# First layer of a four-stage transformer kernel: partial score maxima written into the transposed tile, keys' halves joined in two operations

## The diff under test

The reductions of banks 2 and 3 write their four block maxima straight into `mx`, 32 columns apart. Tile 0 now stands first in these banks, so that its maximum falls on its final place, and the three of tile 2 are reduced to one by a single operation in place of a reduction and a copy; the tile `mp` is gone. Columns of `mx` from 32 on are no longer zero; the rows that they become are not used. For the keys, `lo * (bank - hi) + hi_row * hi + pos` is computed as `lo_row * bank + ((hi_row - lo_row) * hi + pos)`, with a new indicator column `place` that is made once. Both operations stand where the low half was taken before; `kb`'s first half is announced by another semaphore.

```diff
--- before.py
+++ after.py
@@ -241,7 +241,7 @@
         bT = [sc.sb("back_T_hi", [P, KT, S], F16), sc.sb("back_T_lo", [P, KT, S], F16)]
         qq = [sc.sb("q_hi", [P, 2, S], F16), sc.sb("q_lo", [P, 2, S], F16)]
         qs = sc.sb("q_stack", [P, GP, GP, S], F16)
-        kk = [sc.sb("k_hi", [P, S], F16), sc.sb("k_lo", [P, S], F16)]
+        kk = [sc.sb("k_hi", [P, S], F16), sc.sb("k_placed", [P, S], F16)]
         kb = sc.sb("k_both", [P, 2, S], F16)
         kz = sc.sb("k_stack_max", [P, 2, 2, S], F16)
         ks = sc.sb("k_stack", [P, 2, 2, S], F16)
@@ -253,7 +253,6 @@
         ob = sc.sb("ob", [P, 3, 2, TT, EV])
         ro = sc.sb("ro", [P, 3, 2, TT])
         mx = sc.sb("mx", [P, 2, P])
-        mp = sc.sb("mp", [P, 2, 8, TT])
         mh = [sc.sb("m_hi", [32, 2, P], F16), sc.sb("m_lo", [32, 2, P], F16)]
         slh = sc.sb("slopes_hi", [P, H0], F16)
         col = sc.sb("slope_rows", [P, PAIRS])
@@ -298,6 +297,7 @@
         s_kf = sc.sem("s_keys_filled")
         s_kh = sc.sem("s_keys_hi")
         s_kd = sc.sem("s_keys_out")
+        s_kt = sc.sem("s_keys_hi_placed")
         s_kb = sc.sem("s_keys_both")
         s_kr = sc.sem("s_key_stacks_ready")
         s_vf = sc.sem("s_values_filled")
@@ -525,6 +525,8 @@
 
             @block.gpsimd
             def _(pool):
+
+
                 pool.memset(mx[:, :, :], 0.0)
                 pool.memset(N1.ones[:, :], 1.0)
                 pool.memset(v2[:, :, :, E0:EV], 1.0)
@@ -639,7 +641,7 @@
                     return ins
 
 
-                PARTS = (((0, 3, 0),), ((1, 3, 0),), ((0, 2, 0), (0, 0, 3 * P)), ((1, 2, 0), (1, 0, 3 * P)),
+                PARTS = (((0, 3, 0),), ((1, 3, 0),), ((0, 0, 0), (0, 2, P)), ((1, 0, 0), (1, 2, P)),
                          ((0, 1, 0), (1, 1, 2 * P)))
                 XPARTS = (((0, 0, 0),), ((1, 0, 0),), ((0, 1, 0), (0, 3, 3 * P)), ((1, 1, 0), (1, 3, 3 * P)),
                           ((0, 2, 0), (1, 2, 2 * P)))
@@ -886,7 +888,7 @@
 
                 def stack_keys(b, i, e):
                     k, half = (kz, ks)[i], ("even", "odd")[e]
-                    act.wait_ge(s_kb, 2 * b + i + 1)
+                    act.wait_ge(*((s_kd, b + 1), (s_kb, b + 1))[i])
                     if b >= 2:
                         act.wait_ge(*filled[("x", PAIRS * (b - 1) - 1, 4)])
                     act.activation(k[:, b % 2, e, :], kb[:, i, :], ACT.Copy,
@@ -1017,22 +1019,20 @@
                     dve.tensor_tensor(transposed(u, 1), bank_of(u)[:, :].rearrange("p (k c) -> p k c", c=P),
                                       transposed(u, 0), ALU.subtract).then_inc(s_tl, 1)
 
-                def stack_keys(u):
+                def join_keys(u):
+
                     b = u[1]
-                    dve.wait_ge(s_kh, b + 1)
-                    dve.tensor_tensor(kk[1][:, :], bank_of(u)[:, :], kk[0][:, :], ALU.subtract).then_inc(s_kd, 1)
-
-                def join_keys(b):
                     if b >= 1:
                         dve.wait_ge(s_kr, 4 * b)
+                    dve.wait_ge(s_kh, b + 1)
+                    dve.scalar_tensor_tensor(kk[1][:, :], kk[0][:, :], row["place"][:, 0:1], posr[:, :],
+                                             ALU.mult, ALU.add).then_inc(s_kt, 1)
+                    dve.wait_ge(s_kt, b + 1)
+                    dve.scalar_tensor_tensor(kb[:, 0, :], bank_of(u)[:, :], row["lo"][:, 0:1], kk[1][:, :],
+                                             ALU.mult, ALU.add).then_inc(s_kd, 1)
+
+                def add_key_maxima(b):
                     dve.wait_ge(s_kd, b + 1)
-                    tiny(dve.scalar_tensor_tensor(kb[:, 1, :], kk[0][:, :], row["hi"][:, 0:1], posr[:, :],
-                                                  ALU.mult, ALU.add))
-                    dve.scalar_tensor_tensor(kb[:, 0, :], kk[1][:, :], row["lo"][:, 0:1], kb[:, 1, :],
-                                             ALU.mult, ALU.add).then_inc(s_kb, 1)
-
-                def add_key_maxima(b):
-                    dve.wait_ge(s_kb, 2 * b + 1)
                     dve.tensor_scalar(kb[:, 1, :], kb[:, 0, :], row["max"][:, 0:1], None, ALU.add).then_inc(s_kb, 1)
 
                 def evacuate(u):
@@ -1040,7 +1040,7 @@
                     if kind in ("n1", "o", "n2", "n3"):
                         lo4(u)
                     elif kind == "K":
-                        stack_keys(u)
+                        join_keys(u)
                     elif kind == "V":
                         dve.wait_ge(s_vh, b + 1)
                         dve.tensor_tensor(v2[:, b % 2, :, EV:EV + E0],
@@ -1073,7 +1073,7 @@
                         if i < 2:
                             ins = dve.tensor_reduce(m4[:, i, pp, 3:4], bank[:, :], AX.X, ALU.max)
                         elif i < 4:
-                            ins = dve.tensor_reduce(mp[:, g % 2, GP * (i - 2) + pp, :],
+                            ins = dve.tensor_reduce(mx[:, g % 2, :].rearrange("p (o e a t) -> p e a t o", o=4, e=2, t=TT)[:, i - 2, pp, 0, :],
                                                     bank[:, :].rearrange("p (a c) -> p a c", c=P), AX.X, ALU.max)
                         else:
                             ins = dve.tensor_reduce(m4[:, :, pp, 1], bank[:, :].rearrange("p (a c) -> p a c", c=2 * P),
@@ -1090,10 +1090,8 @@
 
                 def join_maxima(g):
                     dve.wait_ge(*emptied[("s", GP * g + 3, 4)])
-                    m3 = mx[:, g % 2, 0:32].rearrange("p (h t) -> p h t", t=TT)
-                    ch.tick(dve.tensor_reduce(m3[:, :, 2], mp[:, g % 2, :, 0:3], AX.X, ALU.max))
-                    ch.settle()
-                    dve.tensor_copy(m3[:, :, 0], mp[:, g % 2, :, 3]).then_inc(s_mx, 1)
+                    m4 = mx[:, g % 2, :].rearrange("p (o h t) -> p h t o", o=4, t=TT)
+                    dve.tensor_reduce(m4[:, :, 2, 0], m4[:, :, 0, 1:4], AX.X, ALU.max).then_inc(s_mx, 1)
 
                 def maxima_lo(g):
                     dve.wait_ge(s_mh, g + 1)
@@ -1146,8 +1144,6 @@
                         variance(u)
                     if 0 <= n - V_LAG and n < NP:
                         sum_reciprocals(n - V_LAG)
-                    if at(n, FRONT["K"]) is not None:
-                        join_keys(at(n, FRONT["K"]))
 
                 def tail_statistics(k, t, rows):
 
@@ -1241,7 +1237,7 @@
         self.trit = keep.sb("tri_T", [P, P], F16)
         self.s_stored = keep.sem("s_fused_stored")
         self.STORED = 16 * KT * G1 * UP // S
-        self.row = {n: keep.sb(f"row_{n}", [P, 1]) for n in ("hi", "lo", "pos", "max", "even", "odd")}
+        self.row = {n: keep.sb(f"row_{n}", [P, 1]) for n in ("hi", "lo", "pos", "max", "even", "odd", "place")}
 
     def prepare(self, sc):
         self.rel = sc.sb("rel", [P, S])
@@ -1353,6 +1349,7 @@
         ch.tick(dve.tensor_tensor(self.trit[:, :], self.trit[:, :], self.tri[:, :], ALU.subtract))
         ch.tick(dve.tensor_scalar(self.posr[:, :], self.pos[:, :], row["pos"][:, 0:1], None, ALU.mult))
         ch.tick(dve.tensor_scalar(row["max"][:, :], row["max"][:, :], MAXU, None, ALU.mult))
+        ch.tick(dve.tensor_tensor(row["place"][:, :], row["hi"][:, :], row["lo"][:, :], ALU.subtract))
 
 
 class FusedUpProjections:
```

## The computation

```python
q = (hidden_states @ Wq).reshape(b, s, NUM_HEADS, HEAD_DIM)
kv = hidden_states @ Wkv
k, v = (kv[..., :HEAD_DIM], kv[..., HEAD_DIM:])
scores = jnp.einsum('bqhd,bkd->bhqk', q, k) * scale
bias = slopes[:, None, None] * (pos[None, None, :] - pos[None, :, None]).astype(jnp.float32)
causal = pos[None, :] <= pos[:, None]
scores = jnp.where(causal[None, None], scores + bias[None], -jnp.inf)
attn = jax.nn.softmax(scores, axis=-1)
out = jnp.einsum('bhqk,bkd->bqhd', attn, v).reshape(b, s, h)
return out @ Wo
```

## Where the time went without the edit

| | before |
|---|---|
| median of 3 runs | 2206.61 us |
| profiled execution | 2208.5 us |
| its span | 2206.4 us |
| mean granted TensorE clock | 0.981 |
| TensorE busy | 2057.1 us (93%) |
| VectorE busy | 1765.1 us (80%) |
| ScalarE busy | 1389.4 us (63%) |
| GpSimd busy | 936.4 us (42%) |

### Its profile

One profiled execution on the slowest core, in us unless ns is written; L12 is line 12 of the kernel. 1 busy time (PEld: TensorE's weight loads), 2 busy tenths in 40 slices (PEclk: granted clock), 3 DMA queues, 4 the chain that ended last, 5 costly groups with the idle time before them and its releaser, 6 DMA issues. The chain is left out here.

```text
span 2206.4 us, 48583 instructions
## 1 busy us (share of the span) xinstructions
PE 2057.1 (93%) x18563; PEld 1245.8 (56%) x18563; DVE 1765.1 (80%) x3711; ACT 1389.4 (63%) x3037; POOL 936.4 (42%) x902
## 2 busy tenths in 40 slices
PE   8788989898868899999999999999999999888998
PEld 3466666566534566666666666666665665534443
DVE  5799998999776887778778878777877887977665
ACT  3465665656456787777777767767777776661222
POOL 0278787869843323323333232333323323253221
PEclk9999999999889999999999999999999999999999
DMA  6110101101122453454444344344344444420000
GB/s 240 47 36 17 55 17 35 48 14 44 45 96 54 80 98 65 91 101 80 72 90 92 70 92 92 61 101 90 62 95 86 73 83 82 98 71 23 35 20 38
DMA packets 390214, 153.81 MB, mean 70 GB/s; under 512 B 358544, under 2 KB 369424, under 8 KB 387936
## 3 DMA queue, kind: packets, MB, share of 16 engines
q1 hardware_dynamic: 389984, 150.71, 31.1%
HBM read 48.69 MB, written 11.53 MB: 27 GB/s over the span
## 5 line engine op out<-in xcount | busy, mean ns | idle before, releaser
L1902 POOL TENSOR_TENSOR q_in_sbuf<-q_in_sbuf,sinq 128x512 f32<-128x512 f32 x128 | 162.5, 1270 | 719.1 <-ACT q_in_sbuf L2034 598.3
L2046 ACT ACTIVATE xp<-xp,nm 128x128 f32<-128x128 f32 (+3 forms) x512 | 281.3, 550 | 199.1 <-DVE nm L2129 199.1
L1928 PE MATMUL bank<-xT_hi,weights_and_hi 128*128 128x512 f16 x1280 | 382.5, 381 | 6.0 <-PEq L103 3.3
L870 ACT ACTIVATE weights_and_hi<-bank,unit 128x512 f32<-128x512 f32 x320 | 213.4, 687 | 173.9 <-PE bank L669 169.8
L2011 ACT ACTIVATE probs_hi<-xp,rl 128x128 f16<-128x128 f32 (+3 forms) x512 | 245.1, 550 | 68.1 <-DVE rl L2149 64.3
L2098 DVE SCALAR_TENSOR_TENSOR probs_lo<-xp,rl,probs_hi 128x128 f16<-128x128 f32 (+3 forms) x512 | 282.3, 612 | 0.0
L2106 DVE TENSOR_TENSOR q1T_lo<-qf,q1T_hi 128x512 f16<-128x512 f32 x128 | 88.4, 690 | 222.2 <-ACT q1T_hi L2025 222.2
L2129 DVE CUSTOM_DVE_ANT_0 xp<-bank,mask,cs 128x128 f32<-128x128 f32 (+3 forms) x512 | 250.3, 544 | 0.0
L1928 PE MATMUL bank<-xT_lo,weights_and_hi 128*128 128x512 f16 x640 | 243.4, 380 | 0.0
L562 POOL CAST weights_and_hi<-weights_and_hi 128x1024 f16<-128x1024 f32 (+1 forms) x192 | 189.4, 1003 | 114.1 <-ACT weights_and_hi L870 113.8
L1928 PE MATMUL bank<-p1T_hi,v_hi 128*128 128x128 f16 x1280 | 221.9, 219 | 3.2 <-DMA p1T_lo<-probs_lo 3.2
(11 more groups left out here) (312 smaller groups left out, 5472.1 us busy)
## 6 DMA issues: line engine op xcount, KB each, us to landing
weights_and_hi<-in_wq SPq DMA_DIRECT2D x8, 1024.0 KB, 5.8
raw_o<-in_wo SPq DMA_DIRECT2D x8, 1024.0 KB, 5.9
x_front<-in_x SPq DMA_DIRECT2D x5, 1024.0 KB, 5.6
q_stack<-q_hi SPq DMA_DIRECT2D x64, 64.0 KB, 2.6
wup<-in_wup SPq DMA_DIRECT2D x3, 1024.0 KB, 12.1
fused_scratch<-weights_and_hi SPq DMA_DIRECT2D x12, 256.0 KB, 2.4
xb<-in_x SPq DMA_DIRECT2D x3, 1024.0 KB, 5.6
x_scratch<-xb SPq DMA_DIRECT2D x3, 1024.0 KB, 4.4
```

The source lines that it names most:

```text
L870: act.activation(px[:, p % 2, i, :], bank_of(("x", p, i))[:, :], ACT.Exp, scale=unit[:, 0:1]).then_inc(s_ed, 1)
L1902: pool.tensor_tensor(qs[:, i % 2, :], qs[:, i % 2, :], rope["sink" if u[0] == "k" else "sinq"][:, :], ALU.mult).then_inc(s_rot, 1)
L1928: ins = pe.matmul(out, lhs(a), rhs(c), start=(first and i == 0), stop=(last and i == 2))
L2046: ins = act.activation(x, x, ACT.Exp, scale=-1.0, bias=nm[:, m % 3, t:t + 1], accum_out=ls[:, m % 3, t:t + 1])
```

## Timing with the edit

The kernel needs nearly the same time, 0.41% less.

| | before | after |
|---|---|---|
| median of 7 runs each | 2209.61 us | 2201.64 us |
| lowest to highest | 2204.81 to 2211.05 us | 2197.44 to 2203.47 us |
| ratio (95% interval) | | 0.9959 (0.995 to 0.9968) |
| profiled execution / its span | 2208.5 / 2206.4 us | 2197.44 / 2195.3 us |
| mean granted TensorE clock | 0.981 | 0.980 |

The kernel became 0.41% faster. Of 2209.6 us that is 9.1 us, with an interval of 7.1 to 11.0 us. The profiled execution of after was the fastest of its seven, so the 11.1 us between the two spans are somewhat more than the change is worth.

A forecast was written before the change was run, and what follows sets the result against it. VectorE was taken to bound the first layer, with TensorE close behind; maxima and keys together save 7 to 14 us of VectorE's time, about 70% passes through, 7.5 us, giving 2199 us from 2206, range 2192 to 2206 us.

The forecast's parts named there:

- VectorE bounds the layer: First layer, some 500 us: VectorE is the fullest engine, 94.13 us of 100, so time taken off it mostly comes off the layer.
- About 70% of VectorE's gain would pass through: First layer: VectorE idles about 6% and TensorE is close behind, so 7 to 14 us saved there gives 7.5 us.
- Keys, 2.4 to 5.2 us of VectorE's time: Keys, four batches: three operations, 11.4 us, become two, 6.2 us; 5.2 us go, or 2.4 if the first takes 1.5 us.
- Maxima, 9 us, or 5 if half of the copy's wait moves: End of each of 16 groups: removing the 9.6 us copy saves about 9 us, or 5 if half its wait moves.
- The case for slower: Key operations ahead of the step's last score reduction, waiting moved to the copy's neighbours, lower TensorE clock: 2212 us; slower, chance 0.06.

## Looking back

### Why the prediction was right, and where a term was off

The kernel went from 2209.61 to 2201.64 us (medians of 7 runs each; ratio 0.9959, interval 0.995 to 0.9968), 9.1 us by the ratio. The forecast was 2199 us, 7.5 us below the first median of before of 2206.61, with a range of 2192 to 2206 us. The time is inside; it lies above 2199 us although more was gained than 7.5, since before itself came out at 2209.61 us with more runs. The main cause is VectorE's time in the first layer, which sets that layer's pace: over the same work, from the third to the sixteenth join of maxima (one join closes each of the 16 groups of head pairs), VectorE was busy 380.1 in place of 387.0 us, and the stretch was 7.9 us shorter. The sum was 7 to 14 us of VectorE's time, of which 70% would pass through. The operations concerned went down by 10.8 us: 5.4 for the keys, and 9.6 for the copy less 0.3 in the join and 3.9 that came back in VectorE's subtractions. So the middle of the sum was met with the keys just past their upper figure and the maxima near their lower one, and that the two made up for each other was luck.

- **VectorE bounds the layer.** Right. TensorE's waits for VectorE's score reductions fell from 39.0 to 34.5 us, and VectorE stayed 94% busy between 200 and 300 us. Its idle time was read from that stretch as 6% of the layer; from 60 to 560 us it was busy 460.2 us of 500, so 8% idle.
- **About 70% of VectorE's gain would pass through.** Not shown to be wrong as a figure: 9.1 of 10.8 us are 84%, with 66 to 102% possible. With one reduction more in each of 16 groups, which adds 9.4 us to VectorE, the changed kernel was 8.6 us slower by the runs (5.8 to 11.4), and from the third join on 5.7 us slower for 7.6 us added, three quarters. The reason given, that VectorE's idle time and TensorE would take the rest, is not what the traces show. Added work was hidden in VectorE's waits for GpSimd: it cost nothing in the five intervals whose subtraction had waited 0.7 us or more.
- **Keys, 2.4 to 5.2 us of VectorE's time.** The upper figure was right. 11.4 us became 6.0, since the new first operation took 0.76 us and not 1.5. With this part alone the kernel was 4.4 us faster (ratio 0.998, interval 0.9971 to 0.9989). It gave about half of the change's gain or more, where the prediction made it the smaller part: one operation of 0.69 us less a batch, and the last one takes 0.75 us on average where the one with two SBUF inputs had taken 1.34 because in three of four batches it met GpSimd's subtraction. Whether reading the bank or its earlier place took that wait away was not separated.
- **Maxima, 9 us, or 5 if half of the copy's wait moves.** The lower figure was near, the upper mis-sized. The copy's time was mostly a wait for GpSimd, seen as busy time: a copy that began 0.04 us behind GpSimd's subtraction took 1.15 us and ended 0.03 us behind it, and one that met nothing took 0.17 us. In the whole change 3.9 of the 9.6 us came back. With this part alone the copy's 9.6 us went, the subtractions of VectorE that stand behind it took 5.5 us more, and the kernel was 1.8 us faster (ratio 0.9992, interval 0.9983 to 1.0001; 3.3 us between first and last join). With the copy only rewritten as a reduction, which does not wait, 6.9 us left that operation, 6.2 us came back in the subtractions, and the time did not change (0.9997, 0.9988 to 1.0006). What the maxima's part saves is the 0.2 us by which the subtraction starts sooner behind the join, and that is worth something only where it puts VectorE ahead of GpSimd: four of the 15 intervals between joins gained 4.0 us together, and the other eleven lost 0.7 us.
- **The case for slower.** The waiting did move from the copy into its neighbour, but not beyond what it had been. The mean clock did not fall (0.981 and 0.980), and the two key operations ahead of the last score reduction cost nothing that shows: the waits for that reduction went from 2.7 to 2.9 us.

The two parts alone give 4.4 + 1.8 = 6.2 us by the runs, where the whole change gave 9.1 us, and 5.2 + 4.2 = 9.4 us from the third join on, where it gave 7.9 us. By the runs the intervals are too wide to say that the rest is more than noise. In the traces the parts overlap: behind joins 11, 12 and 14, counted from 0, the keys alone gained 1.7 us and the maxima alone 3.0 us, and both together 2.9 us. Between the first two joins the whole change gained 1.5 us, where each part alone gained nothing; there TensorE had its full clock in the traced execution of the changed kernel alone (1.00 against 0.75 to 0.91), so how much of that is the change's stays open.

### What to carry to other kernels

A tiny operation with a mean of 0.6 us and a least time of 0.17 us is waiting inside its busy time. Before counting that as a gain, look at which instruction comes next and whether it needs the same thing: if it does, the wait moves there, as 6.2 of 6.9 us did here. Where an operation with two inputs in SBUF stands behind a running subtraction of GpSimd, two ways out can be tried, reading one input from its bank and standing earlier in the step; for the keys both were done at once and the wait went. To size a gain on the engine that sets the pace, add a known amount of work and see how much passes through, and compare the granted clock of the same stretch before reading a difference of 1 or 2 us from single traces.

### What was not expected of the hardware

A lead of a few hundredths of a microsecond decides who waits. In the same group of head pairs VectorE's copy, 0.04 us behind GpSimd's subtraction, took 1.15 us; with VectorE's subtraction 0.05 us ahead instead, it took its bare 1.21 us and GpSimd's took 2.18 in place of 1.16 us. So with the maxima's part alone the steady saving of 0.2 us a group was no steady gain: it came in steps of 0.4 to 1.4 us in four of the fifteen intervals between joins, and the others gained nothing that counts or lost a little.
